# A fused four-layer block: the front mixer staged in groups and halves, router logits by group, and the first gated tiles shared between ScalarE and GpSimd

**Profiler page.** One profiled execution on the slowest core, in us unless ns is written; L12 is line 12 of the kernel. 1 busy time (PEld: TensorE's weight loads), 2 busy tenths in 40 slices (PEclk: granted clock), 3 DMA queues, 4 the chain that ended last, 5 costly groups with the idle time before them and its releaser, 6 DMA issues.

```text
span 373.6 us, 6969 instructions
## 1 busy us (share of the span) xinstructions
PE 296.4 (79%) x2802; PEld 168.5 (45%) x2802; DVE 215.6 (58%) x686; ACT 151.5 (41%) x244; POOL 54.6 (15%) x67
## 2 busy tenths in 40 slices
PE   0727839888978779999998584989999999548990
PEld 0317725566867333333333351445555556223560
DVE  0073397792784756666679486034644637764356
ACT  1012111005442340232323212798888886557520
POOL 8236044202442000000012100000100001100022
PEclk9966758999995589999999856899999999878897
DMA  8999000000000000000000012000000000000001
GB/s 236 337 238 220 2 0 0 2 2 4 3 5 0 0 0 2 0 3 0 0 2 0 2 20 40 6 2 1 2 2 2 2 2 3 0 0 1 2 12 33
DMA packets 10259, 11.04 MB, mean 30 GB/s; under 512 B 8098, under 2 KB 8357, under 8 KB 9971
## 3 DMA queue, kind: packets, MB, share of 16 engines
q1 hardware_dynamic: 9072, 8.06, 9.1%
q10 hardware_dynamic: 819, 2.38, 1.8%
q0 software_dynamic: 336, 0.16, 0.3%
HBM read 10.06 MB, written 0.69 MB: 29 GB/s over the span
## 4 chain that ended last, share of the span: by engine, by line
PE 50%; DVE 22%; ACT 12%; issue 6%; POOL 6%; DMA 2%; POOLq 0%; SPq 0%; DVEq 0%; ACTq 0%
PE ps L223 46%; ACT SP_ L440 6%; DVE Z L536 3%; POOL rstd L292 2%; DVE up_sb L736 2%; DVE mx L620 2%; ACT LQ_ L460 2%; DVE stat L520 2%; DMA qrows<-qp 1%; PE ps L1274 1%; DVE mv L526 1%; DVE up_sb L740 1%; DVE mx L619 1%; ACT up_sb L397 1%; ACT SP_ L382 1%
## 5 line engine op out<-in xcount | busy, mean ns | idle before, releaser
L440 ACT ACTIVATE SP_<-ps 128x1152 f32<-128x1152 f32 x64 | 68.7, 1130 | 19.0 <-PE ps L223 18.9
L223 PE MATMUL ps<-TA,w 64*128 64x384 f32 (+1 forms) x240 | 61.8, 613 | 9.4 <-DVE SP_ L683 4.1
L292 POOL TENSOR_TENSOR rstd<-rstd,mhalf 96x4 f32<-96x4 f32 (+1 forms) x17 | 19.0, 1116 | 256.1 <-DVE rstd L531 256.1
L223 PE MATMUL ps<-RH,LQ_ 102*128 102x384 bf16 x192 | 40.6, 342 | 8.3 <-DMA LQ_<-qrows 6.7
L397 ACT ACTIVATE up_sb<-ps 128x384 f32<-128x384 f32 (+1 forms) x44 | 21.4, 489 | 56.8 <-PE ps L223 55.5
L223 PE MATMUL ps<-SP_,c 128*32 128x192 f32 x768 | 38.8, 336 | 1.5 <-DVE mT L803 0.6
L223 PEld LDWEIGHTS ps<-TA,w 64*128 64x128 f32 (+1 forms) x240 | 21.8, 212 | 29.1 <-issue 11.1
L223 PEld LDWEIGHTS ps<-SP_,c 128*32 128x32 f32 x768 | 22.9, 111 | 15.9 <-issue 10.9
L223 PEld LDWEIGHTS ps<-RH,LQ_ 102*128 102x128 bf16 x192 | 16.1, 101 | 28.7 <-issue 12.0
L736 DVE TENSOR_TENSOR up_sb<-up_sb,ps 128x384 f32<-128x384 f32 (+1 forms) x33 | 18.1, 549 | 13.6 <-ACT up_sb L397 13.4
L223 PE MATMUL ps<-up_sb,c 128*64 128x192 f32 (+1 forms) x176 | 24.0, 352 | 1.9 <-DVE up_sb L740 1.9
(11 more groups left out here) (234 smaller groups left out, 450.9 us busy)
## 6 DMA issues: line engine op xcount, KB each, us to landing
LQ_<-in_rep_dram SPq DMA_DIRECT2D x8, 576.0 KB, 20.1
w<-in_w_dram ACTq DMA_DIRECT2D x1, 1345.5 KB, 10.9
c<-in_c_dram SPq DMA_DIRECT2D x1, 1177.0 KB, 15.3
xP<-in_patches_dram SPq DMA_DIRECT2D x3, 256.0 KB, 4.2
xP<-in_patches_dram ACTq DMA_DIRECT2D x3, 256.0 KB, 6.7
out_dram<-Y SPq DMA_DIRECT2D x8, 48.0 KB, 1.6
qrows<-qp SPq DMA_DIRECT2D x2, 144.0 KB, 4.4
LQ_<-qrows SPq DMA_DIRECT2D x16, 18.0 KB
```

Source lines behind the costliest of these rows:

```text
L223: return nc.tensor.matmul(out_, lhsT, rhs, start=start, stop=stop, **k)
L292: nc.gpsimd.tensor_tensor(part, part, mhalf[:, 0:tiles], ALU.pow).then_inc(S["rstd"], 1)
L440: nc.scalar.activation(TH[:, r % 4, :, :], ps[:, 3 * (r % 2):3 * (r % 2) + 3, 0:CW], ACT.Tanh).then_inc(S["tanh"], 1)
```

**Timings so far.**

- time, median of 3 (lowest to highest): 376.37 us (376.06 to 377.1)
- the profiled execution: 375.3 us, span 373.6 us
- busy: TensorE matmul: 296.4 us, 79% of the span
- VectorE: 215.6 us, 58%
- ScalarE: 151.5 us, 41%
- GpSimd: 54.6 us, 15%
- chain that ended last, by engine: PE 50%, DVE 22%, ACT 12%, issue 6%, POOL 6%

**Task.**

```python
h = concatenate([embed(x), txt], axis=1)
h = h + mix(layernorm(h))          # first layer
h = h + ffn(layernorm(h))          # second layer
h = h + additive_attention(layernorm(h)); h = h + moe(layernorm(h))   # third and fourth

def mix(x):                        # N = 192
    scores = (x @ Wa.T) @ (x @ Wb.T).T * (1 - eye(N))
    return (scores @ (x @ Wu.T + bu) / N) @ Wr.T + x

def ffn(x):
    x = x + causal_attention(rmsnorm(x, ln1_w)) @ wo.T     # rope on q and k, 4 heads
    flat = rmsnorm(x, ln2_w)
    weights = renormalised_top_2(softmax(flat @ router_w.T))
    for e in range(8):
        hh = silu(flat @ w1[e].T) * (flat @ w3[e].T)
        out = out + weights[:, e:e+1] * (hh @ w2[e].T)
    return x + out
```

**Change tried.** The front mixer is done by group (transposes, products) and by half (sums, second matrix, result) instead of in whole passes. The normalisations subtract the mean in one instruction for a group while GpSimd forms the root, and multiply in another. The rows `Z` of the residual are formed by one instruction among the scores. Scores begin with the first image's keys, the router's logits are formed by group, and filler matmuls are put in the front. In pair 0 of the mixture ScalarE copies the second projection out of PSUM for eight tiles and GpSimd multiplies them; VectorE forms the last three.

```diff
-EARLY = 6
+EARLY = 9
+POOLED = 8
+XB = (0, 1, 3, 3)
...
+            for m in range(POOLED):
+                pool.wait_ge(S["u3"], m + 1)
+                nc.gpsimd.tensor_tensor(BW0[:, m, :], silu[:, m % 2, :], bw[:, m % 2, :], ALU.mult).then_inc(S["bw"], 1)
...
+            rows_in(0)
+            values_in(0)
+            rows_in(1)
+            values_in(1)
+            rows_in(2)
+            sums_in(0)
+            values_in(2)
+            rows_in(3)
+            products_in(0)
+            values_in(3)
+            sums_in(1)
+            products_in(1)
...
+                if m < POOLED:
+                    act.wait_ge(S["silu"], m + 1)
+                    nc.scalar.copy(bw[:, m % 2, :], ps[:, 3 * (m % 2) + 1, 0:CW]).then_inc(S["u3"], 1)
...
-            norm(H, Z, "z1")
+            def centred(g):
+                t = slice(4 * g, 4 * g + 4)
+                return marked(V_.tensor_tensor(Z[:, t, :], H[:, t, :], bc(mv[:, t, 0], D), ALU.subtract))
+
+            def scaled(dst, factor, g):
+                t = slice(4 * g, 4 * g + 4)
+                return V_.tensor_tensor(dst[:, t, :], Z[:, t, :], bc(factor[:, t], D), ALU.mult)
+
+            n_centred = {}
+            for g in range(PAIRS + 1):
+                if g < PAIRS:
+                    seen(stats(H, g))
+                    seen(moments(g))
+                    variance(g)
+                    n_centred[g] = centred(g)
+                if g:
+                    seen(n_centred[g - 1])
+                    dve.wait_ge(S["rstd"], ROOT["z1"] + g)
+                    scaled(Z, rstd, g - 1).then_inc(S["z1"], 1)
...
+            seen(count[0])
+            attended(0)
+            second_stats(0)
+            seen(weighted_values(3))
+            n_diagonal = diagonal(1)
+            queries_input(0)
+            seen(n_diagonal)
+            n_own = own_values(1)
+            second_stats(1)
+            seen(n_own)
+            attended(1)
+            queries_input(1)
+            second_stats(2)
+            second_stats(3)
+            queries_input(2)
+            queries_input(3)
             for g in range(PAIRS):
 
-                standard(H, Z, rstd, g).then_inc(S["z2"], 1)
                 dve.wait_ge(S["qk_mm"], g + 1)
...
+                if b == 1:
+                    dve.wait_ge(S["rstd"], ROOT["z2"] + 1)
+                    V_.tensor_tensor(Z[:, :, :], Z[:, :, :], bc(rstd[:, :], D), ALU.mult).then_inc(S["z2"], 1)
...
-            for m in range(3, MT):
+            dve.wait_ge(S["bw"], POOLED)
+            for m in range(POOLED, MT):
                 unweighted(m)
...
+            pe.wait_ge(S["gc_ready"], 1)
+            pe.wait_ge(S["ld_b"], 48)
+            keep_busy(9)
+            transposes(Z, S["z1"], S["zT_mm"], (0,))
+            keep_busy(2)
+            products(0)
+            transposes(Z, S["z1"], S["zT_mm"], (1,))
+            summed(0)
+            products(1)
+            transposes(Z, S["z1"], S["zT_mm"], (2,))
+            summed(1)
+            products(2)
+            transposes(Z, S["z1"], S["zT_mm"], (3,))
+            summed(2)
+            through_weights(0)
+            products(3)
+            others(0)
+            summed(3)
+            keep_busy(1, 0)
+            through_weights(1)
+            keep_busy(1, 0)
+            others(1)
+            keep_busy(4, 0)
...
             input_rows(0)
+            queries_keys_values(0)
             input_rows(1)
-            queries_keys_values(0)
+            keep_busy(2, 3)
+            queries_keys_values(1)
             input_rows(2)
-            queries_keys_values(1)
             input_rows(3)
             queries_keys_values(2)
             queries_keys_values(3)
...
-            keep_busy(9, 3)
-            pe.wait_ge(S["keys"], PAIRS)
             pe.wait_ge(S["vall"], 1)
-            for b in range(B):
+            pe.wait_ge(S["rope_cs"], PAIRS - 1)
+            scores(0)
+            pe.wait_ge(S["rope_cs"], PAIRS)
+            for b in range(1, B):
                 scores(b)
...
+            router_rows(0)
+            logits(0)
+            router_rows(1)
+            logits(1)
+            router_rows(2)
+            router_rows(3)
+            logits(2)
+            logits(3)
...
-                after(pe, "bw", g * MT + max(m - 1, 0))
+                if isinstance(g, int) and g == 0 and m <= POOLED + 1:
+                    after(pe, "u3", m - 1)
+                else:
+                    after(pe, "bw", g * MT + max(m - 1, 0))
```

More of the change, by code:

```diff
@@ L353, in feature_major, with rows_in, values_in, sums_in @@
                     nc.scalar.copy(dst[0:D, g * CW:(g + 1) * CW], bank(g, D, CW)).then_inc(ready, 1)
-            feature_major(TA, S["zT_mm"], S["zT"])
-            for q in range(PAIRS):
+            def rows_in(q):
+                act.wait_ge(S["zT_mm"], q + 1)
+                nc.scalar.copy(TA[0:D, q * CW:(q + 1) * CW], bank(q, D, CW)).then_inc(S["zT"], 1)
+            def values_in(q):
                 act.wait_ge(S["gv_mm"], q + 1)
                 nc.scalar.copy(V[:, 4 * q:4 * q + 4, :], bank(4 + q, P, 4, 2 * D)[:, :, D:2 * D]).then_inc(S["v_sb"], 1)
[L360 to L365, removed]
+            def sums_in(half):
+                act.wait_ge(S["zv_mm"], half + 1)
+                nc.scalar.copy(ZV[:, 4 * D * half:4 * D * (half + 1)], bank(half, D, 4 * D)).then_inc(S["zv"], 1)
+            def products_in(half):
+                act.wait_ge(S["p_mm"], half + 1)
+                nc.scalar.copy(PB[0:D, 4 * half:4 * half + 4, :], bank(2 + half, D, 4, D)).then_inc(S["p_sb"], 1)
+            rows_in(0)
[10 more added lines that the diff above has]
+            products_in(1)
+            for g in range(PAIRS):
+                act.wait_ge(S["xT_mm"], g + 1)
+                nc.scalar.copy(TB[0:D, g * CW:(g + 1) * CW], bank(XB[g], D, CW)).then_inc(S["xT"], 1)
             act.wait_ge(S["v_mm"], 1)
@@ L370, in _ @@
                 act.wait_ge(S["mT_mm"], g + 1)
-                nc.scalar.copy(mT[:, 2 * g:2 * g + 2, :].rearrange("p b n -> p (b n)"), bank(g, 128, CW)).then_inc(S["mT"], 1)
+                nc.scalar.copy(mT[:, 2 * g:2 * g + 2, :].rearrange("p b n -> p (b n)"), bank(4 + g, 128, CW)).then_inc(S["mT"], 1)
             def squares(g):
@@ L496, in _, with link @@
             count = [0]
-            def link(ins, base=0, beside=None):
+            def link(ins, base=0):
                 count[0] += 1
                 ins.then_inc(S["dve"], 1)
-                if beside is not None:
-                    unweighted(beside)
                 dve.wait_ge(S["dve"], base + count[0])
@@ L559, in _, with weighted_values, diagonal, own_values @@
             dve.wait_ge(S["ld_txt"], 32)
-            norm(H, Z, "z1")
+            def centred(g):
[15 more added lines that the diff above has]
+                    scaled(Z, rstd, g - 1).then_inc(S["z1"], 1)
+            dve.wait_ge(S["z1"], PAIRS)
+            def weighted_values(q):
+                dve.wait_ge(S["v_sb"], q + 1)
+                return marked(V_.tensor_tensor(Y[:, 4 * q:4 * q + 4, :], bank(4 + q, P, 4, 2 * D)[:, :, 0:D],
+                                               Z[:, 4 * q:4 * q + 4, :], ALU.mult))
+            def diagonal(half):
+                t = slice(8 * half, 8 * half + 8)
+                return marked(V_.tensor_reduce(dg[:, t], Y[:, t, :], axis=X, op=ALU.add))
+            def own_values(half):
+                t = slice(8 * half, 8 * half + 8)
+                return marked(V_.tensor_tensor(Y[:, t, :], V[:, t, :], bc(dg[:, t], D), ALU.mult))
+            weighted_values(0)
+            seen(weighted_values(1))
+            seen(diagonal(0))
+            own_values(0)
+            weighted_values(2)
             dve.wait_ge(S["ld_w64"], 16)
@@ L566, in _, with attended, second_stats @@
             V_.tensor_scalar(w64[:, r0:w31], w64[:, r0:w31], w("ln2"), None, ALU.mult).then_inc(S["lnw_ready"], 1)
[L567 to L576, removed]
-                dve.wait_ge(S["lo_mm"], q + 1)
[L578 to L583, removed]
+            def attended(q):
+                t = slice(8 * q, 8 * q + 8)
+                dve.wait_ge(S["lo_mm"], q + 1)
+                link(V_.tensor_tensor(Y[:, t, :], bank(2 + q, P, 8, D), Y[:, t, :], ALU.subtract))
+                dve.wait_ge(S["hz1"], 1)
+                V_.scalar_tensor_tensor(H[:, t, :], Y[:, t, :], 1.0 / N, HZ[:, t, :], ALU.mult, ALU.add).then_inc(S["h1"], 1)
+                dve.wait_ge(S["h1"], q + 1)
             def queries_input(g):
+                seen(n_centred[g])
                 dve.wait_ge(S["rstd"], ROOT["xn"] + g + 1)
-                standard(H, XN, r2, g).then_inc(S["xn"], 1)
-            for g in range(PAIRS):
+                scaled(XN, r2, g).then_inc(S["xn"], 1)
+            def second_stats(g):
                 t = slice(4 * g, 4 * g + 4)
@@ L649, in residual @@
             def residual(b):
+                dve.wait_ge(S["z2"], 1)
                 dve.wait_ge(S["pr_mm"], b + 1)
@@ L696, in _ @@
```

(60 more changed lines are left out.)

10 lines of the change are left out of this document (3 added, 7 removed).

**Forecast.** Before the scores, hand-overs rather than any engine were taken to bound the kernel. Gains of 16 us (front), 0.5 (logits) and 0.5 (pair 0) gave 376.4 - 17 = 359.4 us, range 353.5 to 365.5.

**Effect.** New time over old: 0.943, so faster.

The changed kernel takes 357.9 us, the median of four executions (353.14 to 359.1), against 376.74 us for the kernel before beside it. The ratio, 0.943 with an interval of 0.9332 to 0.9528, is taken from the two faster executions (353.14 and 357.3 us) alone, since the two others count as slow; the medians give 0.950. Six more executions later had a median of 357.5 us (353.32 to 362.3). The times spread because TensorE's granted clock falls among the scores in some executions and not in others, and because the stage ahead of them does not always take the same time, as the experiments show. The profiled execution took 357.3 us, and its span is shown here.

The account below looks back on a forecast made before the run.

Parts of the forecast that it names:

- The front: Stages before the first row maximum: work by group and half overlaps VectorE's; 16 us gained in all.
- the fillers: Filler matmuls in the front: running at the low clock, they may give back 1 us.
- the stage behind the first normalisation: Up to the first row maximum: 43 us become about 23 of VectorE plus some 5 of waits; 15 us gained.
- The first normalisation: Start of the front: with GpSimd's root hidden, an estimated 2 us gained.
- The residual rows: Between rotary products: four pieces of about 1.5 us leave the chain; one instruction of 1.3 us comes back.
- The scores: Among the row maxima: one larger residual instruction, estimated at 1.3 us, comes back; no other change counted.
- The logits: After the router rows: half of 5.31 us could overlap, but groups go in order behind copies; 0.5 us gained.
- Pair 0: Mixture: three 0.46 us products leave the top-two chain; GpSimd's eight tiles and late transposes take most back; 0.5 us gained.
- The strongest way to a slower kernel: In-order queues block, fillers at low clock eat the front's gain, GpSimd slows to 2 us a tile: 380 us; slower 0.03.

**Why the prediction was right, and where it was not.**

The forecast was 359.4 us, range 353.5 to 365.5, faster; measured were 357.9 us, 18.8 us less than the kernel before. The main cause is the front: from the copy of the embedded rows into `H` to the first row maximum it takes 35.3 us instead of 55.1. The prediction's terms for the front and the logits were too small, its term for pair 0 has about the predicted size between the two traces for a reason that it did not name, and a loss among the scores was not foreseen at all. That the total came within 1.5 us is luck: these errors cancel.

**The front: the mechanism held, 16 us were forecast, 19.8 measured in the profiled executions (17.1 with the longest front, 38.0 us, that the changed kernel showed).** The prediction said that whole passes of 32 matmuls, their copies and the statistics stood behind one another and that, taken by group and half, they would shrink towards VectorE's own sum. With the fillers left out of the changed kernel the front still takes 40.7 us, so the order alone brings 14.4 us of the 19.8. The prediction booked the fillers as a loss of 1 us. They are a gain: without them the front is 2.7 to 5.4 us longer, with TensorE at 0.63 of its clock from 18 to 32 us instead of 0.76 to 1.00, and 51 fillers put into the old order alone make it 4.1 us shorter (372.21 us in all). For the stage behind the first normalisation the prediction put 43 us down to 28, of which 23 were VectorE's work and 5 its waits; from the last normalised rows to the first maximum the traces show 43.2 us before and 26.6 after, of which VectorE works 22.3. So that sum was right to within 1.5 us. Of the 16.6 us gained, 11.5 are time in which VectorE had stood idle (15.8 us, now 4.3).

**The first normalisation: 2 us forecast, 3.2 measured.** From the copy to the last normalised rows it took 11.9 us before and 8.7 after; GpSimd's root, 1.0 to 1.1 us a group, runs beside the next group's statistics, and one subtraction and one product of 0.41 us each stand where four pieces took 0.98 us together.

**The residual rows: 4.7 us forecast, more measured.** Four pieces of 1.5 us were to leave the chain and one instruction to come back. The four take 0.98 and three times 1.65 us in the kernel before, nearly the 6 us counted, but only two of them stand in its chain. With the four pieces put back alone into the changed kernel, the first maximum came 7.9 us later. The step that failed is the price of a piece: the prediction counted its duration, but the first piece also waited 2.45 us for a root over all tiles (1.89 us in the kernel before), and behind TensorE's wait of 3.12 us six projection matmuls took 4.21 us at a granted clock of 0.50 instead of 2.18 at 1.00.

**The scores: forecast unchanged but for the 1.3 us of that instruction, measured 6.2 us longer.** This step failed. Placed behind the second image's maxima, the instruction holds VectorE for 1.1 us, TensorE waits 1.23 us, and in three of the five traces with this wait the granted clock then falls (0.54 on average from 58 to 73 us in the profiled execution, between the levels of 2.4 and 1.2 GHz), so that the scores, which had hidden behind the maxima, become the chain. With the instruction behind the last maximum the stretch takes 13.9 instead of 19.7 us and the kernel 354.1 us; with that order and a pause of TensorE alone at the same place the kernel takes 359.5 us, and its clock falls too. So the pause is what costs, and not the work on VectorE. Why the clock falls behind it in some executions and not in others was not settled: in two traces, one with the old pair 0 and one without the fillers, it stayed at 1.00 behind the same 1.23 us, and the stretch took 14.9 us. The change also leaves out nine filler matmuls that stood ahead of the scores; no run puts them back, so whether they would have held the clock is open. The Trainium skill, page "TensorE: Matmul & The Clock Gate", section "HAM oscillation — how this bites in real kernels", describes waits for DMA, longer than this one, that throttle the array again and again; the traces agree in the order alone, a wait and then the low clock, and show it behind a shorter wait and not every time.

**The logits: 0.5 us forecast, 1.9 measured between the two traces, 0.9 to 1.4 in the stretch when they were put back in one pass.** The term was too small. The prediction feared that groups taken in order, each behind a copy, would eat the overlap. Half of the matmuls (2.64 us of 5.31) did move ahead of the last copy, and a part of that was kept.

**Pair 0: 0.5 us forecast, 0.6 measured, and 0.0 when it was put back (16.95 against 16.93 us from the logits' maximum to the first spread weights, in two traces whose scores kept the clock).** Alone in the old kernel it gave a ratio of 0.9974 (0.9937 to 1.0011). The prediction had GpSimd's eight tiles and the late transposes take back what the three removed products gave. What takes it back is VectorE itself: its products in the choice of the top two take up to 1.13 us beside GpSimd's instead of 0.29, and the choice 13.2 us instead of 9.4 although three tiles have left it. They wait: each two-input operation of the choice that began while GpSimd multiplied a tile ended 0.14 to 0.15 us behind the end of that tile in the changed kernel's trace, and so cost what was left of it. With GpSimd on 8 of 384 columns the choice takes 8.3 us and the way to the spread weights falls by 3 us. The Trainium skill, page "SBUF — State Buffer", section "Who interferes with whom", states this: a VectorE instruction with two SBUF inputs contends with a GpSimd instruction that reads SBUF, and `tensor_reduce` never does. The trace agrees: reductions stay at 0.28 us.

**The strongest way to a slower kernel, 380 us, did not come.** It needed queues that block each other in a front at the low clock and eat its gain. Even with the fillers left out, at 0.63 of the clock from 18 to 32 us, the front kept 14.4 us of its gain. GpSimd was not slowed beside VectorE (1.00 us a tile); VectorE was.

**What to carry to other kernels.**

In a stage that hand-overs bound, count TensorE's idle time twice: for itself, and for the clock that the matmuls behind it may run at. A 1.2 us instruction belongs where no matmul waits for it; moved from behind the second image's maxima to behind the eighth's, it was worth 3.6 us here. Before giving elementwise work to GpSimd, look at what VectorE does at that time: its two-input products in SBUF each waited for the end of GpSimd's product here, reductions (0.28 us) and products from PSUM (0.54 to 0.56 us, beside GpSimd's work or not) did not, and VectorE may form the tiles itself at no loss (353.4 us with six tiles beside the choice and none on GpSimd, against 354.1 with eight on GpSimd, not told apart).

**What the runs showed of the hardware that was not expected.**

One pause of 1.2 to 1.5 us was followed by a fall of the granted clock, from 1.00 to 0.54 over the next 15 us, although TensorE had been busy for 3.72 of the 4.17 us ahead of it; and the fall does not come in every execution: behind the same pause of 1.23 us the clock fell in three traces and stayed in two.

Operations with one SBUF input wait for GpSimd too, when they begin beside one of its products: with the residual instruction last, a cast that began beside a tile took 1.00 us and one that began behind GpSimd's last tile 0.22, and an addition of a constant took 0.96 us where the kernel before shows 0.17. Which engine begins first decides: in the same trace two-input products that began up to 0.16 us ahead of a GpSimd tile took their 0.29 us. In the changed kernel's trace a reciprocal begun beside a tile keeps its 0.25 us, and GpSimd's roots of 96x4 elements, 1.1 us each, did not hold VectorE's products of the first normalisation (0.41 us).
